# An attention layer on one core: x's high and low pieces in one home that begins 8 bytes behind a multiple of 64 bytes

## The diff under test

Before, the high and the low pieces lie in four homes, two of each, which all begin at multiples of 64 bytes. After, they are four slices of one home that is 4 x 768 + 128 elements wide, and the slices begin at its third element, 8 bytes behind its start. Each slice is 3072 bytes a partition, so all four begin 8 bytes behind a multiple of 64, in the same order as before. Homes that are placed later move up by 512 bytes a partition. Instructions, waits and transfers are the same.

```diff
         xT_raw = pair("xT_raw", [P, C, T])
-        xT_hi = pair("xT_hi", [P, C, T], F32R)
-        xT_lo = pair("xT_lo", [P, C, T], F32R)
+
+        x_parts = sb("x_parts", [P, 4 * C * T + P], F32R)[:, 2:4 * C * T + 2].rearrange(
+            "p (k c t) -> p k c t", k=4, c=C)
+        xT_hi, xT_lo = ([x_parts[:, 2 * k + i] for i in range(2)] for k in range(2))
         resid = pair("resid", [P, J, H])
```

## The program it belongs to

```python
q, k, v = heads(x @ Wq + bq), heads(x @ Wk + bk), heads(x @ Wv + bv)
scores = einsum('bhqd,bhkd->bhqk', q, k) / sqrt(64)
probs = softmax(scores + where(adj, 0, -9e15), axis=-1)
ctx = einsum('bhqk,bhkd->bhqd', probs, v)
out = layernorm(x + ctx @ Wf + bf)
```

## Where the time went without the edit

| | |
|---|---|
| time, median of 3 (lowest to highest) | 596.53 us (596.43 to 596.92) |
| the profiled execution's own time; its span | 597.85 us; 596.0 us |
| TensorE matmuls busy (PE) | 586.5 us, 98% |
| TensorE weight loads busy (PEld) | 536.2 us, 90% |
| VectorE (DVE), ScalarE (ACT), GpSimd (POOL) busy | 454.2, 406.2, 470.5 us |
| mean granted clock of TensorE | 0.997 of full speed |

### Profiler output for the unedited kernel

How to read it: one execution, slowest core, us unless ns; L and a number is a source line. 1 busy time by engine, 2 the same in 40 slices (tenths; PEclk the granted TensorE clock), 3 DMA queues, 4 the chain that set the end, 5 groups by cost and what they waited for, 6 DMA issues and landing times.

```text
span 596.0 us, 15196 instructions
## 1 busy us (share of the span) xinstructions
PE 586.5 (98%) x4849; PEld 536.2 (90%) x4849; DVE 454.2 (76%) x1577; ACT 406.2 (68%) x1229; POOL 470.5 (79%) x419
## 2 busy tenths in 40 slices
PE   8999999999999999999999999999999999999995
PEld 7989988999989999999999989999989999889974
DVE  5766877788877778777878777878777878777887
ACT  5888666678666687666687666787666786666770
POOL 0779878987778877788887789877789777789773
PEclk9999999999999999999999999999999999999998
DMA  8255456665565665655655555655555656565672
GB/s 247 69 145 130 125 161 159 164 157 150 156 158 157 169 149 146 162 157 156 176 144 150 157 156 157 179 142 148 156 157 158 185 134 150 145 168 141 153 194 79
DMA packets 69975, 91.56 MB, mean 154 GB/s; under 512 B 10304, under 2 KB 65856, under 8 KB 69952
## 3 DMA queue, kind: packets, MB, share of 16 engines
q1 hardware_dynamic: 69952, 91.27, 58.2%
HBM read 29.89 MB, written 12.58 MB: 71 GB/s over the span
## 4 chain that ended last, share of the span: by engine, by line
PE 96%; DVE 2%; DMA 1%; issue 0%; POOL 0%; POOLq 0%; SPq 0%
PE bank_s L269 68%; PE bank_c L338 14%; PE bank_s L320 13%; DMA xT_raw<-xT_dram 1%; PE bank_c L269 1%; PE bank_s L429 0%; PE bank_s L436 0%; PE bank_c L436 0%; PE bank_c L366 0%; DVE stats L668 0%; DVE y L663 0%; DVE probs L632 0%; POOL rstd L826 0%; DVE xT_lo L685 0%; POOLq L37 0%
## 5 line engine op out<-in xcount | busy, mean ns | idle before, releaser
L820 POOL TENSOR_TENSOR probs<-probs,inv 128x512 f32<-128x512 f32 x192 | 196.1, 1042 | 88.6 <-DVE inv L639 88.6
L490 ACT ACTIVATE probs<-probs,least 128x256 f32<-128x256 f32 x384 | 190.8, 499 | 8.2 <-DVE least L632 8.0
L632 DVE CUSTOM_DVE_ANT_0 probs<-bank_s,mask 128x256 f32<-128x256 f32 x384 | 140.9, 417 | 42.0 <-PE bank_s L320 42.0
L652 DVE STREAM_TRANSPOSE blocks<-probs 128x512 f32<-128x512 f32 x186 | 129.7, 702 | 35.1 <-POOL probs L820 35.1
L527 ACT COPY v<-bank_s 128x384 f32<-128x384 f32 x62 | 26.8, 483 | 157.4 <-PE bank_c L338 156.5
L832 POOL TENSOR_TENSOR qk_lo<-qk,qk_hi 128x512 fp32r<-128x512 f32 x93 | 124.8, 1356 | 0.3 <-ACT qk_hi L513 0.2
L269 PE MATMUL bank_s<-xT_hi,wq_hi 128*128 128x256 f32 x288 | 83.6, 291 | 1.0 <-DVE xT_hi L682 1.0
L338 PE MATMUL bank_c<-probsT,v 128*64 128x256 f32 x720 | 84.3, 383 | 0.0
L269 PE MATMUL bank_s<-xT_hi,wk_hi 128*128 128x256 f32 x288 | 80.7, 280 | 0.0
L269 PE MATMUL bank_s<-xT_lo,wq_hi 128*128 128x256 f32 x288 | 80.1, 279 | 0.2 <-DVE xT_lo L685 0.2
L269 PE MATMUL bank_s<-xT_hi,wk_lo 128*128 128x256 f32 x288 | 80.4, 279 | 0.0
(11 more groups left out here) (80 smaller groups left out, 1445.7 us busy)
## 6 DMA issues: line engine op xcount, KB each, us to landing
probsT<-blocks SPq DMA_DIRECT2D x480, 96.0 KB, 2.1
xT_raw<-xT_dram SPq DMA_DIRECT2D x32, 384.0 KB, 3.1
resid<-x_dram SPq DMA_DIRECT2D x32, 384.0 KB, 4.7
out_dram<-y SPq DMA_DIRECT2D x31, 384.0 KB, 5.0
adj_in<-adj_dram SPq DMA_DIRECT2D x32, 64.0 KB, 2.7
blocks<-blocks SPq DMA_DIRECT2D x16, 96.0 KB, 2.2
wq_raw<-wq_dram SPq DMA_DIRECT2D x3, 192.0 KB, 4.9
wk_raw<-wk_dram SPq DMA_DIRECT2D x3, 192.0 KB, 4.7
```

What stands on the lines that cost most here:

```text
L490: e = act.activation(probs[:, h, j, :], probs[:, h, j, :], ACT.Exp, bias=least[:, h, j:j + 1], scale=-1.0, accum_out=total[:, h, j:j + 1])
L632: m = dve.tensor_tensor_reduce(probs[:, h, j, :], bank_s[h][:, j * T:(j + 1) * T], mask[par][:, j, :], -SCALE, LEAST_START, ALU.add, ALU.m ...
L652: t = dve.transpose(blocks[par][:, :, :, h].rearrange("p k r j b -> p j (k r) b"), probs[:, h].rearrange("p j (m a) -> p j m a", a=BLOCK))
L820: pool.tensor_tensor(probs[:, h], probs[:, h], inv[:, h, :].unsqueeze(2).to_broadcast((P, J, T)), ALU.mult).then_inc(probs_done[h], 1)
```

## On the chip

The edit hardly moved the run time (+0.25%).

The kernel after takes 598.24 us (median of 8, 597.9 to 598.62) against 596.58 us before in the same comparison (596.19 to 597.07): a ratio of 1.0025, with a 95% interval of 1.0014 to 1.0035, so 0.8 to 2.1 us slower. The forecast was 594.7 us and faster.

What follows compares the result with a forecast made beforehand. TensorE was taken to bound the kernel. From 596.5 us, 1.8 us was subtracted for v and zero entered for q and k, giving 594.7 us, with a range of 588 to 602.

Steps and rivals of the forecast that it cites:

- The bound: TensorE bounds the kernel, 96% of the chain that ended last; a change to one matmul reaches the end almost undiluted.
- the zero for q and k: The 1728 q and k matmuls streaming x, every 117.9 ns, entered the sum with zero, for want of a row.
- The gain in v: v's 576 matmuls, loading x as weights, go from 176.7 ns to the output product's 173.5: 1.8 us less.
- The rival: Streamed 1024-byte runs touch 17 blocks of 64, not 16: up to 12.7 us more, about 609 us; slower had chance 0.31.

## Looking back

### Why the prediction was wrong

**The bound was right.** The forecast said that TensorE is the path and that a nanosecond on one matmul reaches the end. The chain of waits is 97% TensorE after the change, and 1.20 us more in 29 slots of TensorE's timeline (a slot is one turn of the pipeline, with the matmuls of one batch for each product) goes with 1.66 us more in the time, for which the interval allows 0.8 to 2.1.

**The step that failed is the zero for q and k.** The forecast put the 1728 matmuls that stream x into the sum with nothing, for want of a row, and let the sum rest on the 576 of v. Measured, these are where the loss is: q and k went from 6.465 to 6.499 us a slot, 0.6 ns for each of its 54 matmuls. This is the main cause, and runs show it. With x streamed from 8 bytes behind a multiple of 64 and v's weights loaded from elsewhere, q and k stayed at 6.503 us, the kernel took 597.83 us against 596.78 (a ratio of 1.0020, from 1.0010 to 1.0030), and 29 slots took 0.93 us more, most of the 1.20. With x streamed from multiples of 64 and only v's weights loaded from 8 bytes behind one, q and k were at 6.465 us, the kernel at 596.97 us (1.0008, from 0.9998 to 1.0018), and 29 slots took 0.27 us more. With the one home at a multiple of 64 everything was as before, 596.72 us against 596.78, so neither the single home nor the 512 bytes by which later homes moved had a part.

**The gain in v was mis-sized, and then given back.** The forecast took the difference between v, 176.7 ns a matmul, and the output product, 173.5, for an effect of the place of x, and counted on all of it: 1.8 us. v gained 0.015 us a slot, about 0.5 us over 31 slots, and the output product behind it lost 0.028 a slot in its first matmuls, at 0.17 to 0.19 us a step where it had 0.17. Its own operands had not moved within 64 bytes. So the pace of a product is not set by the places of its own operands alone. With x at multiples of 64 and only the weights of q and k moved by 32 bytes, v fell to 3.145 us, twice the gain that the move of x brought, with its own operands at their places within 64 bytes; in that run's second slot, where q and k ahead of it had run slower, v still took 3.185. When x was streamed from 8 bytes behind and v loaded from another home at a multiple of 64, v fell as far, to 3.146 us, the output product rose to 3.242, and the sum stayed within 0.004 us of before. The pace of one stretch can't be carried over to another as the effect of one operand's place, and a gain in one must be sought in the sum of both. How one acts on the next stays open.

**The rival had the right side and the wrong law.** The forecast's way to a slower kernel was that a run of 1024 bytes that begins off a multiple of 64 touches one more block of 64; a full sixteenth would cost 12.7 us. The side was right, and the loss in q and k came out at about a tenth of that: 0.034 us a slot, 1.1 us over 32 batches. But with 4, 8, 16 and 32 bytes of offset, which all cross one more block, q and k took 6.475, 6.499, 6.492 and 6.572 us: not one price. The page "SBUF — State Buffer" of the Trainium skill, in its section "Specifications (TRN2)", tells of lines of 16 bytes and of a penalty for each new line. With 16 bytes of offset a run touches as many such lines as with none, and q and k still took 0.027 us a slot more; here the measurement decides, and lines of 16 bytes do not explain the loss.

**What stays open is the law.** With the weights of q and k moved along with x to 8 bytes, q and k became slower still, 6.583 us (the kernel at 599.96 us, 1.0054 of before); with both at 32 bytes they were back at 6.469 (595.57 us, 0.9984); with the weights alone at 32 and x at multiples of 64 they fell to 6.408 (594.62 us, 0.9966, from 0.9955 to 0.9978). So it isn't the streamed run's place alone, nor its distance from the loaded weights alone. Nor do both places together settle it: with both at 32 bytes q and k ran at 113.3 ns a matmul in the second slot and at 117.8 in every later one. And no run moved x or the weights by 64, 128 or 256 bytes, so it isn't shown that 64 is the block that counts. The page "TensorE: Matmul & The Clock Gate" of the Trainium skill, in Part 2, "What happens when you issue a matmul", says that the streamed operand and the weight load have read ports of their own, so that a load takes nothing from a running matmul. These runs show that the place of the loaded weights changes the pace of back-to-back matmuls; whether by the load's own time or by a meeting of the two reads, they do not tell.

### What to carry to other kernels

In a stretch where matmuls stand back to back, moving the two operands within 64 bytes changed the steady pace by 0.9% down to 1.8% up (6.408 to 6.583 us for 54 of them, against 6.465). The pace hangs on what runs around the stretch as well, so the stretch behind is to be read with it. It can be read from start to start in a middle slot long before it shows in the time. Count the matmuls that stream a moved operand as well as those that load it, and put a bound on a term for which there is no row rather than zero. When two profiled spans agree and the times don't, compare the same stretch of repeated work in both: here the opening of one profiled execution hid the whole loss.

### What the runs showed of the hardware that was not expected

The best pair of places measured is not the most regular one: with only the pieces of Wq and Wk moved to 32 bytes behind a multiple of 64, the kernel was 0.34% faster than with all at multiples of 64. q and k gave 0.057 us a slot of that, v, whose operands had not moved within 64 bytes, 0.032, and the output product took 0.022 back. The fastest q and k of all, 113.3 ns a matmul, ran in one slot only, with both operands at 32; no run held that pace.

GpSimd's subtraction that makes the low piece of x became faster with the offset. These are lines of the groups of instructions, count, busy us and mean ns of one, before and then after:

```profile
L804 POOL TENSOR_TENSOR xT_lo<-xT_raw,xT_hi 128x768 fp32r<-128x768 f32 x31 | 56.8, 1832 | 15.2 <-ACT xT_hi L499 15.2
```
```profile
L806 POOL TENSOR_TENSOR x_parts<-xT_raw,x_parts 128x768 fp32r<-128x768 f32 x31 | 48.0, 1550 | 14.0 <-ACT x_parts L501 14.0
```

It took 1551 ns with 4 bytes too, but 1827 with 16, 1837 with 32 and 1848 with none. In the three homes that it touches, `xT_raw` always lies at a multiple of 64. The gain of 8.8 us in GpSimd's busy time bought nothing, since GpSimd is not on the path. Nor did it slow q and k: with 16 and 32 bytes GpSimd kept its old pace, and q and k were slower all the same, at 6.492 and 6.572 us.
